# Low-rank projection moved into the attention loop of a transformer layer, with weighted latents formed for two head pairs at a time

## What was changed

The projection stage of its own is gone. Its work for one batch is cut into pieces that stand in the attention loop's steps: two batches ahead the normalised rows, their transposes and the projection (steps 4 to 7, and squares in step 0 of the next batch), one batch ahead the RMS norm, the rotary keys and the transposes (steps 0 to 5). All of these share PSUM bank 6. Batch 0 and the first half of batch 1 are taken ahead of the loop. The statistics of all four quarters of the tokens are taken in the folding stage, where only the first quarter was. `weigh` and `project` work on two pairs instead of four, with one PSUM bank instead of two. In the feed-forward, VectorE's `normed2` of two batches ahead comes behind `split_act` and `split_h`. The feed-forward weights are loaded earlier. The removed lines of the projection stage are in the listing above and are left out here.

```diff
-NG = NP // 4
+NG = NP // 2
...
+            def turn_x(n):
+                pe.wait_ge(p_xhat, n + 1)
+                if later(n, 1):
+                    pe.wait_ge(k_done, n)
                 for k in range(KD):
                     for t in range(NT):
+                        last = nc.tensor.transpose(bank[6][:, k * S + t * P:k * S + t * P + P],
+                                                   xhat[:, t * D + k * P:t * D + k * P + P], ident[:, :])
                 last.then_inc(p_ht, 1)
...
+            def project_x(n, t):
+                if t == 0:
+                    pe.wait_ge(p_hsb, n + 1)
+                else:
+                    pe.wait_ge(p_raw, 2 * n + 1)
+                for k in range(KD):
+                    c0 = k * S + t * P
+                    last = mm(bank[6][:, 0:WA], h_t[:, c0:c0 + P], wa_t[:, k * WA:k * WA + WA], start=(k == 0), stop=(k == KD - 1))
+                last.then_inc(p_proj, 1)
+            def turn_q(n):
+                pe.wait_ge(p_rows, n + 1)
                 for t in range(NT):
+                    for part in range(2):
+                        c0 = t * QL + part * (QL - P)
+                        last = nc.tensor.transpose(bank[6][:, part * S + t * P:part * S + t * P + P], qn[:, c0:c0 + P], ident[:, :])
+                last.then_inc(p_turned_q, 1)
+            def turn_keys(n):
+                pe.wait_ge(p_rows, n + 1)
+                pe.wait_ge(q_split, n + 1)
                 for t in range(NT):
...
+                    last = nc.tensor.transpose(bank[6][:, t * P:t * P + P], keys[:, t * P:t * P + P], ident[:, :])
+                last.then_inc(p_turned_k, 1)
...
                     for q0, n in ((0, P), (P, S)):
-                        key = (key_t[:, bass.ds(b * S, n)], key_sw[:, bass.ds((b % 2) * S, n)])[j]
+                        key = flat(key_pair)[:, bass.ds((b % 2) * 2 * S + j * S, n)]
...
                     pe.wait_ge(lat_ready, b + 1)
                 if later(b, 1) or g >= 1:
-                    pe.wait_ge(a_olo, 2 * n2)
-                for i in range(4):
+                    pe.wait_ge(a_olo, n2)
+                for i in range(2):
                     for j in range(2):
-                        pe.wait_ge(a_pt[j], 4 * n2 + i + 1)
+                        pe.wait_ge(a_pt[j], 2 * n2 + i + 1)
                     for k, (c0, n) in enumerate(((0, S), (S, P))):
                         for j in range(2):
-                            last = mm(bank[5 + i // 2][64 * j:64 * j + 64, (i % 2) * S + S - n:(i % 2) * S + S], lat_now[:, k * KL:k * KL + KL],
-                                      pt[:, i, j, c0:c0 + n], start=(i % 2 == 0 and k == 0), stop=(k == NT - 1), skip_group_check=True)
+                            last = mm(bank[5][64 * j:64 * j + 64, i * S + S - n:i * S + S], lat_now[:, k * KL:k * KL + KL],
+                                      pt[:, i, j, c0:c0 + n], start=(i == 0 and k == 0), stop=(k == NT - 1), skip_group_check=True)
...
-            def project(b, g, half, pairs):
+            def project(b, g, first=False):
                 n2 = NG * b + g
-                pe.wait_ge(a_olo, 2 * n2 + half + 1)
-                if g == 0 and half == 0 and later(b, 1):
+                pe.wait_ge(a_ohi, n2 + 1)
+                if g == 0 and not first:
                     pe.wait_ge(a_gated, b)
-                for i in pairs:
-                    w = slice((4 * g + 2 * half + i) * D, (4 * g + 2 * half + i) * D + D)
+                for i in range(2):
+                    w = slice((2 * g + i) * D, (2 * g + i) * D + D)
                     for t in range(NT):
-                        last = three(bank[7][:, t * D:t * D + D], (o_hi[:, i * S + t * P:i * S + t * P + P], o_lo[:, i * S + t * P:i * S + t * P + P]),
-                                     (wout_hi[:, w], wout_lo[:, w]), g == 0 and half == 0 and i == 0 and t == 0,
-                                     g == NG - 1 and half == 1 and i == 1, skip_group_check=True)
-                if 1 in pairs:
-                    last.then_inc(a_out, 1)
+                        dst, rows = bank[7][:, t * D:t * D + D], slice(i * S + t * P, i * S + t * P + P)
+                        mm(dst, o_hi[:, rows], wout_hi[:, w], start=(g == 0 and i == 0 and t == 0), stop=False, skip_group_check=True)
+                        mm(dst, o_hi[:, rows], wout_lo[:, w], start=False, stop=False, skip_group_check=True)
+                pe.wait_ge(a_olo, n2 + 1)
+                for i in range(2):
+                    w = slice((2 * g + i) * D, (2 * g + i) * D + D)
+                    for t in range(NT):
+                        last = mm(bank[7][:, t * D:t * D + D], o_lo[:, i * S + t * P:i * S + t * P + P], wout_hi[:, w], start=False,
+                                  stop=(g == NG - 1), skip_group_check=True)
+                last.then_inc(a_out, 1)
             def before(b, p, lag):
...
-                    if p % 4 == 1 and (not first or p >= 5):
-                        weigh(*group(b, p, 5))
-                    if p % 4 == 2 and (not first or p >= 6):
-                        project(*group(b, p, 6), 0, (0, 1))
-                    if p % 4 == 3 and (not first or p >= 7):
-                        project(*group(b, p, 7), 1, (0,))
-                    if p % 4 == 0 and not first:
-                        project(*group(b, p, 8), 1, (1,))
+                    if p == 2 and not last:
+                        turn_q(b + 1)
+                    if p == 4 and not last:
+                        turn_keys(b + 1)
+                    if p == 5 and not late:
+                        turn_x(b + 2)
+                    if p >= 6 and not late:
+                        project_x(b + 2, p - 6)
+                    if p % 2 == 0 and (not first or p >= 4):
+                        project(*group(b, p, 4), first and p == 4)
+                    if p % 2 == 1 and (not first or p >= 3):
+                        weigh(*group(b, p, 3))
...
+            turn_x(0)
+            project_x(0, 0)
+            project_x(0, 1)
+            turn_q(0)
+            turn_keys(0)
+            turn_x(1)
             queries(0, 0)
+            project_x(1, 0)
             queries(0, 1)
+            project_x(1, 1)
             attention(0, first=True)
-            with pe.Fori(1, B - 1) as b:
...
-                if n == 4:
-                    link(statistics(0))
-                    moments(0)
-            shift(0)
+                if n >= 4:
+                    link(statistics(n - 4))
+                    moments(n - 4)
+            for q in range(4):
+                shift(q)
             leave(dve, "vector")
...
+            def normed(n):
+                if not isinstance(n, int) or n >= 1:
+                    dve.wait_ge(p_hsb, n)
+                v.tensor_copy(mod_col[:, :], mod_t[:, :].rearrange("p (n b) -> p n b", b=B)[:, :, bass.ds(n, 1)]
+                              .rearrange("p n a -> p (n a)"))
                 for t in range(NT):
+                    g = n * NT + t
+                    last = v.tensor_scalar(xhat[:, t * D:t * D + D], x_sb[:, bass.ds(g * D, D)],
                                            tok_rstd[:, bass.ds(g, 1)], tok_shift[:, bass.ds(g, 1)], ALU.mult, ALU.add)
                 last.then_inc(p_xhat, 1)
...
+            def mean_eps(n):
+                dve.wait_ge(p_sq, 2 * n + 2)
+                if not isinstance(n, int) or n >= 1:
+                    dve.wait_ge(p_rms, n)
+                v.tensor_scalar_add(rms_var[:, :], sumsq[:, :], RMS_EPS).then_inc(p_eps, 1)
+            def rows(n):
+                dve.wait_ge(p_rms, n + 1)
+                if not isinstance(n, int) or n >= 1:
+                    dve.wait_ge(p_turned_q, n)
+                    dve.wait_ge(p_turned_k, n)
+                if not isinstance(n, int) or n >= 2:
+                    dve.wait_ge(lat_ready, n - 1)
+                r0, r1, r2 = QL + KL, QL + KL + DR // 2, WA
+                v.tensor_tensor(kr_cos[:, :, :], raw[:, :, r0:r2], rope_tok[:, :, 0:DR], ALU.mult)
+                v.tensor_tensor(kr_sin[:, :, 0:DR // 2], raw[:, :, r1:r2], rope_tok[:, :, DR:DR + DR // 2], ALU.mult)
+                v.tensor_tensor(kr_sin[:, :, DR // 2:DR], raw[:, :, r0:r1], rope_tok[:, :, DR + DR // 2:2 * DR], ALU.mult).then_inc(p_kr, 1)
                 for t in range(NT):
+                    rq, rk = rms_r[:, 2 * t:2 * t + 1], rms_r[:, 2 * t + 1:2 * t + 2]
+                    v.tensor_scalar(qn[:, t * QL:t * QL + QL], raw[:, t, 0:QL], rq, None, ALU.mult)
+                    v.tensor_scalar(keys[:, t * P:t * P + KL], raw[:, t, QL:QL + KL], rk, None, ALU.mult)
+                    v.tensor_scalar(flat(lat)[:, bass.ds((n % 2) * NT * KL + t * KL, KL)], raw[:, t, QL:QL + KL], rk, None, ALU.mult)
+                dve.wait_ge(p_kr, n + 1)
+                for t in range(NT):
+                    def runs(a):
+                        return a.rearrange("p (h g j) -> p h g j", h=2, g=2)
```

(190 more changed lines are left out.)

308 lines of the change are left out of this document (59 added, 249 removed).

## The computation

```python
mod = (_silu(c) @ wmod).reshape(16, 6, 1, 256)
sa, ca, ga, sb, cb, gb = (mod[:, i] for i in range(6))
ga, gb = (2 * (g >= 0) - 1) * maximum(abs(g), 0.25)      # for each of the two gates
h = layernorm(x) * (1 + ca) + sa
q = rmsnorm(h @ wq_a.T, q_norm_w) @ wq_b.T               # rank 192 -> 16 heads x (128 + 64)
kv = h @ wkv_a.T                                         # 64 latent + 64 rotary
kv_dec = rmsnorm(kv[..., :64], kv_norm_w) @ wkv_b.T      # 16 heads x (128 key + 128 value)
probs = softmax(causal(q_with_rope @ k_with_rope.T * SCALE))
x = x + ga * ((probs @ v) @ wo.T)
h = layernorm(x) * (1 + cb) + sb
h = h + sigmoid(h @ router_w + router_b) * (gelu(h @ w1 + b1) @ w2 + b2)     # feed-forward, on all rows
x = x + gb * h
```

## The kernel as it stood

| what | value |
|---|---|
| time, median of 3 runs | 960.65 us |
| profiled execution: its own time, its span | 961.9 us, 960.1 us |
| TensorE (PE) busy | 899.4 us, 94% of the span |
| GpSimd (POOL) busy | 683.6 us, 71% |
| ScalarE (ACT), VectorE (DVE) busy | 627.0 us (65%), 619.0 us (64%) |
| chain of work that ended last, by engine | PE 70%, POOL 12%, issue 6%, DVE 6% |

### Its profile

One profiled execution on the slowest core, in us unless ns is written; L12 is line 12 of the kernel. 1 busy time (PEld: TensorE's weight loads), 2 busy tenths in 40 slices (PEclk: granted clock), 3 DMA queues, 4 the chain that ended last, 5 costly groups with the idle time before them and its releaser, 6 DMA issues.

```text
span 960.1 us, 24251 instructions
## 1 busy us (share of the span) xinstructions
PE 899.4 (94%) x6920; PEld 802.5 (84%) x6920; DVE 619.0 (64%) x2752; ACT 627.0 (65%) x2110; POOL 683.6 (71%) x896
## 2 busy tenths in 40 slices
PE   4887978999999999999999999999998989999996
PEld 1555657899999989999998998999987889999996
DVE  2268645676766766766766766766777666666664
ACT  1336656777877777777777777778766645555553
POOL 2016547888888888888888889888888366666662
PEclk9559988999999999999999999999999999999999
DMA  8900010000000000000000000000003011111111
GB/s 274 251 0 1 0 30 9 2 8 0 5 5 0 5 5 0 5 5 0 5 0 5 5 0 5 5 0 5 5 1 105 12 55 55 55 50 46 44 40 39
DMA packets 23534, 27.61 MB, mean 29 GB/s; under 512 B 2016, under 2 KB 20528, under 8 KB 23248
## 3 DMA queue, kind: packets, MB, share of 16 engines
q1 hardware_dynamic: 22656, 26.68, 9.3%
q10 hardware_dynamic: 816, 0.54, 0.2%
q0 software_dynamic: 32, 0.03, 0.1%
HBM read 22.99 MB, written 4.26 MB: 28 GB/s over the span
## 4 chain that ended last, share of the span: by engine, by line
PE 70%; POOL 12%; issue 6%; DVE 6%; SPq 2%; ACT 2%; DMA 1%; POOLq 0%; DVEq 0%; ACTq 0%
PE bank L579 17%; PE bank L605 9%; PE bank L590 8%; PE bank L423 5%; PE bank L425 5%; PE bank L424 5%; PE bank L558 3%; PE bank L559 3%; PE bank L564 3%; PE bank L565 3%; PE bank L560 3%; POOL f_out L1538 2%; POOL f_gate L1535 2%; POOL h_m L1482 1%; PE bank L509 1%
## 5 line engine op out<-in xcount | busy, mean ns | idle before, releaser
L1470 POOL TENSOR_TENSOR probs<-probs,row_inv 128x256 f32<-128x256 f32 (+1 forms) x256 | 209.7, 840 | 39.2 <-DVE row_inv L923 31.5
L1241 ACT ACTIVATE probs<-scored,row_min 128x128 f32<-128x128 f32 (+1 forms) x512 | 226.1, 445 | 1.5 <-DVE row_min L897 0.3
L895 DVE CUSTOM_DVE_ANT_0 scored<-bank,mask_pad 128x128 f32<-128x128 f32 x256 | 73.2, 286 | 119.5 <-issue 108.3
L1251 ACT ACTIVATE pt<-bank 128x384 f32<-128x384 f32 x128 | 63.0, 492 | 123.8 <-PE bank L590 123.8
L579 PE MATMUL bank<-key_t,query 128*128 (+2 forms) x512 | 109.4, 337 | 1.5 <-POOL query L1460 1.5
L1458 POOL TENSOR_TENSOR query<-pe_rot,pe_cos 64x256 f32<-64x256 f32 x128 | 92.7, 725 | 24.0 <-ACT query L1231 18.3
L1455 POOL TENSOR_TENSOR pe_rot<-pe_rot,rope 128x256 f32<-128x256 f32 x128 | 95.8, 748 | 18.2 <-DVE pe_rot L908 14.8
L897 DVE CUSTOM_DVE_ANT_0 scored<-bank,mask_pad 128x256 f32<-128x256 f32 x256 | 107.4, 420 | 0.0
L590 PE MATMUL bank<-ident,probs 128*128 128x128 f32 x768 | 105.2, 273 | 1.5 <-DVE pt L916 1.0
L579 PE MATMUL bank<-key_sw,query 128*128 (+2 forms) x512 | 104.8, 327 | 0.0
L590 PEld LDWEIGHTS bank<-ident,probs 128*128 128x128 f32 x768 | 90.3, 141 | 17.3 <-POOL probs L1470 5.3
(11 more groups left out here) (170 smaller groups left out, 2753.0 us busy)
## 6 DMA issues: line engine op xcount, KB each, us to landing
x_sb<-in_L_attn_hidden_states SPq DMA_DIRECT2D x4, 1024.0 KB, 12.7
mod_h<-mod_rows SPq DMA_DIRECT2D x16, 256.0 KB, 3.4
out_x<-f_out SPq DMA_DIRECT2D x16, 256.0 KB, 2.1
key_t<-in_L_attn_wo SPq DMA_DIRECT2D x1, 2048.0 KB, 17.9
mod_g<-mod_rows SPq DMA_DIRECT2D x16, 128.0 KB, 2.9
gate_a<-mod_rows SPq DMA_DIRECT2D x16, 128.0 KB, 2.9
qn_t<-in_L_ffn_w SPq DMA_DIRECT2D x2, 1024.0 KB, 7.1
qn_t<-in_L_wmod SPq DMA_DIRECT2D x1, 1536.0 KB, 10.2
```

The lines of the kernel that those rows point to most:

```text
L895: v.tensor_tensor_reduce(out=o[:, 0:P], in0=s[:, 0:P], in1=mask_pad[:, P:2 * P], scale=-SCALE, scalar=3.0e38, op0=ALU.add, op1=ALU.min, ac ...
L1241: last = a(probs[:, p % 2, j, c], scored[:, p % 2, j, c], ACT.Exp, scale=-1.0, bias=row_min[:, p % 2, n:n + 1], accum_out=row_sum[:, p % 2 ...
L1470: last = g.tensor_tensor(part, part, inv[:, :, t:t + 1].broadcast_to([P, 2, n]), ALU.mult)
```

## Expected

TensorE was taken to bound the attention loop. From 960.65 us, 1.5 net for the move (48.5 gained, 47 paid) and 7 for the feed-forward order came off, 4.5 of waits were added: about 956.5 us, within 944 to 968.

## Timing with the edit

The kernel needs nearly the same time, 0.46% more.

The changed kernel takes 964.78 us (median of 5 runs, 964.58 to 965.55), against 960.65 us before (five runs, 959.00 to 961.43): a ratio of 1.0046, with a 95% interval of 1.0031 to 1.0061. It is slower by 0.3 to 0.6%. The profiled execution took 964.78 us with a span of 963.0 us, 2.9 us longer than the span before.

The account below looks back on a forecast made before the run.

Parts of the forecast that it names:

- Ahead of the loop the change gains 48.5 us: Before the attention loop: without the projection stage, scores start near 100 us instead of 148.6 us, gaining 48.5 us.
- TensorE pays for the moved work in full, 47 us: Attention loop: projection and transposes add 3.3 us of TensorE per batch; fourteen batches and a rest make 47 us.
- Work in the loop is hidden for every engine but TensorE: Attention loop: TensorE, busy 548.0 of 550 us, sets the pace, so other engines' moved work costs nothing.
- the rows on VectorE, about 3 us in one step, hold TensorE up by 0.3 us a batch: Attention loop: VectorE's rows and the shared bank delay TensorE in most batches, 4 to 5 us in all.
- The feed-forward order gains 7 us: Feed-forward: moving `normed2` from ahead of the third `split_act` saves 0.5 us in each of 14 waits, 7 us.
- the loop's account: Attention loop: 47 us of moved TensorE work plus 4.5 us of waits, 51.5 us expected.
- The other side that the prediction named: Attention loop: one-bank pieces make TensorE wait over 1 us per batch, 15 us or more, near 968 us; slower had 0.26.

## Looking back

### Why the prediction was wrong

The main cause of the slowdown: the projection moved from a stage of its own into a loop that TensorE already filled, and there it costs more than it saved ahead of it. The loop grew by 65.1 us, the way to the first scores shrank by 48.0. The feed-forward order, which has nothing to do with the move, gives 14.2 us back between the two profiled executions; with this order alone the kernel before takes 948.7 us, so the rest of the change loses about 16 us (964.78 - 948.7).

The 65.1 us have three parts. Two come from runs, the third is what they leave.
- With `weigh` and `project` for two pairs alone, the kernel before grows by 5.6 us in this stretch: 9.5 us up to the last scores (a batch by 0.64), less 3.9 us at the end of the loop.
- With the eleven VectorE operations for the moved rows (rotary products, normalised queries, keys and latents; the code calls them `rows`) spread over three steps, the changed kernel loses 9.2 us in this stretch and takes 953.99 us, a ratio of 0.993: faster than before. So the burst that they make in one place decides the sign.
- 65.1 - 5.6 - 9.2 = 50.3 us are TensorE's own work on the projection and the waits for VectorE that spreading left. That this work is paid was shown by leaving part of it out: 1.9 us of matmuls less in each batch, 0.3 of them in the step that VectorE holds up, made the batch 1.47 us shorter and the kernel take 943.46 us, while that step did not shorten at all.

The lengths of the steps of one batch give the parts in another way: of the 4.67 us that a batch grew, 3.3 us are TensorE's own work on the projection, 1.0 us is lost to VectorE in one step, and 0.4 us remains for the smaller blocks (alone they cost 0.64; why it is less here was not tried). Over 14 batches these are 46, 14 and 6 us. So waiting for VectorE cost about 14 us, of which spreading won back 9.2.

Point by point:
- *Ahead of the loop the change gains 48.5 us*: right; 48.0 were measured, with 8.9 us for the statistics (8 expected) and a chain of 25.0 us (25 expected). The 25 us had been put down without a sum, so that they fit to the tenth is in part luck.
- *TensorE pays for the moved work in full, 47 us*: right in mechanism and in size (46 us by the steps).
- *The regrouping to two pairs*: the sum had no term for it. The same matmuls in twice as many blocks were taken to cost the same. They cost 5.6 us.
- *Work in the loop is hidden for every engine but TensorE; the rows on VectorE, about 3 us in one step, hold TensorE up by 0.3 us a batch, 4 to 5 us with the shared bank*: right place, wrong size. VectorE had room on average, with 376.6 us of 550 busy, but not in that step. The operations took 4.2 us, not 3, and the step lost about 1.0 us in each batch, because not only the transposes of the queries wait for VectorE but also, behind the mask, the low part of the output (`o_lo`).
- *The feed-forward order gains 7 us, 0.5 of each wait of 0.75*: right in mechanism, about half the size. Nearly the whole wait went (10.5 us of waits for `act_lo` became 1.1), and a batch became 0.85 us shorter, 12 us in all by the medians. The first batch became 2.9 us shorter, of which some 1.5 us belong to the lower granted clock (0.51 for 3.5 us) in the profiled execution of the kernel before.

The step that failed is thus the loop's account: 51.5 us were expected and 65.1 came, 13.6 more, because the waits for VectorE were put at 4.5 us and cost about 14, and the regrouping was put at nothing and cost 5.6. The feed-forward's gain beyond the forecast, 5 us by the medians and 7 between the profiled executions, covered a third to a half of that, not all. The other side that the prediction named, waits for VectorE and ScalarE of over 1 us in each batch and an end near 968 us, describes the waits that came, for VectorE alone. With the 7 us that were expected of the feed-forward the kernel would have taken about 970 us (964.78 + 12 - 7). That 964.78 us lies near the forecast of 956.5 is luck in this sense: errors of opposite sign partly cancelled.

### What to carry to other kernels

Work moves into a loop for nothing only if the engine that paces the loop has no part in it. Where it has, set what goes ahead of the loop against that engine's own part of the moved work (here 48.0 us against about 46): next to nothing was left here to pay for any new wait. When work of a second engine is put into a pipelined loop, look at its load in the very step and not at its mean, and put the work in small portions between the operations that the pacing engine waits for: the same eleven operations cost 9.2 us less in three places than in one. And a change made of several parts is worth timing part by part: the smallest one here, two lines moved, was worth 12 us by itself and hid the loss of the others.

### What the runs showed of the hardware

VectorE operations whose operands lie in SBUF took far longer when they began while a GpSimd operation was running. In the changed kernel `kr_cos` began at 357.13 us while GpSimd normalised (356.47 to 358.08) and took 1.10 us; in the run with the rows spread over three steps it took 0.29 us, begun while GpSimd was idle (348.27 to 348.65):

```profile
346.66 1.61 POOL L1413 TENSOR_TENSOR probs<-probs,row_inv 128x256 f32<-128x256 f32 x2 [1.47 <-DVE row_inv L909]
348.52 0.29 DVE L835 TENSOR_TENSOR kr_cos<-raw,rope_tok 128x128 f32<-128x128 f32 x1
348.65 0.75 POOL L1391 TENSOR_TENSOR pe_rot<-pe_rot,rope 128x256 f32<-128x256 f32 x1 [0.38 <-DVE pe_rot L894]
```

The same holds for others in the changed kernel: 0.78 against 0.30 us for the two halves of the queries, 0.73 against 0.24 for the latents, and each long one ends when a GpSimd operation has just ended. An operation of 0.24 us that began at 359.66, 0.04 us ahead of GpSimd's next, was not lengthened. The four long ones took 2.3 us more than their short counterparts (for the long `kr_sin`, 0.75 us, the other one of 0.21), so beside an idle GpSimd the burst of 4.2 us would be about 2 us, an estimate. This was read from times that coincide; no run took GpSimd's operations away. The Trainium skill, "SBUF — State Buffer", section "SBUF: two separate sides", says that VectorE and GpSimd share one pair of ports, and that, for a VectorE operation in a 2-port mode or with two inputs in SBUF, whichever starts first holds the pair for its whole instruction while the other is blocked; the trace agrees for `kr_cos`, which has two inputs in SBUF, with 1.10 us against 0.29.

The other surprise is the price of a block of matmuls: 0.15 us more for 32 records in two blocks than in one, and 0.11 us more for the first scores behind a block. What of this is the change between kinds of matmuls, and what the start of a block, was not tried.

A long wait of TensorE stood ahead of a lower granted clock once, and once not. In the kernel before, a wait of 2.14 us that ended at 773.84 us was followed by a granted clock of 0.51 from 774.4 to 777.9 us. With two pairs alone a wait of 2.2 us for the same operand was left, and the clock read 1.00 through the feed-forward up to its last 5 us.
